# Masking the attention probabilities of four heads with two GpSimd selects in one transformer layer

## The diff under test

The eight tiles `probs` of one head each become two tiles of four heads each (the same bytes). ScalarE still writes one head at a time. GpSimd waits until the four heads of a group have their exponentials, and then masks all four with one select of 128x1024 (both diagonal blocks of each head) and one of 128x512 (the third block), where it ran a 128x256 and a 128x128 select after each head. Its calls for a group stand where the fourth head's were: ahead of L808 (after head 3), L791 (after head 7), and, for the third group, behind L797 to L801, which stay after head 9. TensorE waits for a count per group in place of one per head.

```diff
-        probs = [sb(f"probs{i}", [P, 3 * P], held=phase1) for i in range(NPB)]
+        probs = [sb(f"probs{i}", [P, HG, 3 * P], held=phase1) for i in range(2)]
...
-            def causal(b, j):
-
-
-                J = NH * b + j
-                pool.wait_ge(exp_done, J + 1)
+            def causal(b, g):
+
+
+                pool.wait_ge(exp_done, NH * b + HG * g + HG)
                 settle(pool, pool_passed)
-                pr = probs[j % NPB]
-                d = pr[:, 0:2 * P].rearrange("p (a q) -> p a q", a=2)
+                pr = probs[g % 2]
+                d = pr[:, :, 0:2 * P].rearrange("p h (a q) -> p h a q", a=2)
                 gp.affine_select(out=d, in_=d, compare_op=ALU.is_ge, fill=zero, base=0,
-                                 pattern=[[0, 2], [1, P]], channel_multiplier=-1)
-                e = pr[:, 2 * P:3 * P]
+                                 pattern=[[0, HG], [0, 2], [1, P]], channel_multiplier=-1)
+                e = pr[:, :, 2 * P:3 * P]
                 gp.affine_select(out=e, in_=e, compare_op=ALU.is_ge, fill=zero, base=-1,
-                                 pattern=[[-1, P]], channel_multiplier=1).then_inc(sel_done, 1)
+                                 pattern=[[0, HG], [-1, P]], channel_multiplier=1).then_inc(sel_done, 1)
...
                 for j in range(NH):
-                    if has(n):
-                        causal(n, j)
+                    if has(n) and j % HG == HG - 1:
+                        causal(n, j // HG)
...
-                s.activation(probs[j % NPB][:], ps_s[j % 2][:, P:4 * P], ACT.Exp,
+                s.activation(probs[j // HG % 2][:, j % HG], ps_s[j % 2][:, P:4 * P], ACT.Exp,
                              scale=SM_SCALE).then_inc(exp_done, 1)
...
-                pe.wait_ge(sel_done, NH * b + HG * g + HG)
+                pe.wait_ge(sel_done, G * b + g + 1)
```

More of the change, by code:

```diff
@@ L1163, in values @@
                     q = slice(32 * c, 32 * c + 32)
-                    mm(ps_o[q, 0:T], v_aug[par][:, 0, j, :], probs[j % NPB][:, P:3 * P], start=True,
+                    mm(ps_o[q, 0:T], v_aug[par][:, 0, j, :], probs[g % 2][:, c, P:3 * P], start=True,
                        stop=False, tile_position=(0, 32 * c))
@@ L1168, in values @@
                     q = slice(32 * c, 32 * c + 32)
-                    last = mm(ps_o[q, P:T], v_aug[par][:, 1, j, :], probs[j % NPB][:, 0:P], start=False,
+                    last = mm(ps_o[q, P:T], v_aug[par][:, 1, j, :], probs[g % 2][:, c, 0:P], start=False,
                               stop=True, tile_position=(0, 32 * c))
```

## What the kernel has to compute

```python
q, k, v = (layernorm(x) @ W.T for W in (Wq, Wk, Wv))       # to (B, 256, 16, 8)
q, k = rotary(q), rotary(k)
scores = einsum('bhqd,bhkd->bhqk', q, k) * 8 ** -0.5
mask = (j > i) | (j < i - 127)                             # i: query, j: key
attn = softmax(where(mask, -inf, scores))
x = x + layernorm(attn @ v @ Wo.T + bo)
x = x + layernorm(experts(layernorm(x)))
```

## Where the time went without the edit

| | |
|---|---|
| device time, median of 3 | 944.02 us (lowest 943.74, highest 945.45) |
| profiled execution, its own time | 942.99 us |
| profiled execution, span of the instructions | 941.3 us |
| PE busy | 793.2 us (84%) |
| DVE busy | 783.5 us (83%) |
| ACT busy | 589.6 us (63%) |
| POOL busy | 551.1 us (59%) |
| selects of `probs` on POOL, L818 and L821 | 213.2 us and 149.2 us, 512 of each |

### Its profile

How to read it: one execution, slowest core, us unless ns; L and a number is a source line. 1 busy time by engine, 2 the same in 40 slices (tenths; PEclk the granted TensorE clock), 3 DMA queues, 4 the chain that set the end, 5 groups by cost and what they waited for, 6 DMA issues and landing times.

```text
span 941.3 us, 23514 instructions
## 1 busy us (share of the span) xinstructions
PE 793.2 (84%) x6290; PEld 590.8 (63%) x6290; DVE 783.5 (83%) x2516; ACT 589.6 (63%) x1349; POOL 551.1 (59%) x1345
## 2 busy tenths in 40 slices
PE   1799999889999989999999898999999789996470
PEld 0466766666666666666666666666667367765470
DVE  7778899899989888898999898989886688884681
ACT  1477777777777777777777677777776324341351
POOL 5266666666666566666666666666567137776424
PEclk9999999999999999999999999999999799999595
DMA  9000000000000000000000000000000281111210
GB/s 262 10 1 1 2 1 1 0 0 0 0 0 0 0 0 0 0 0 0 0 0 0 0 0 0 0 0 0 0 1 2 58 257 45 34 45 30 55 52 21
DMA packets 27521, 20.71 MB, mean 22 GB/s; under 512 B 4384, under 2 KB 22560, under 8 KB 27488
## 3 DMA queue, kind: packets, MB, share of 16 engines
q1 hardware_dynamic: 24368, 18.97, 7.0%
q0 software_dynamic: 3120, 1.35, 0.7%
HBM read 11.24 MB, written 9.08 MB: 22 GB/s over the span
## 4 chain that ended last, share of the span: by engine, by line
PE 42%; DVE 18%; issue 16%; ACT 13%; POOL 8%; DMA 1%; DVEq 0%; POOLq 0%; ACTq 0%
PE ps_o L1164 6%; PE ps_a L1140 6%; ACT k_diag L943 6%; PE ps_a L1141 5%; PE ps_w L1105 5%; POOL slot_tok L866 5%; PE ps_w L1098 5%; ACT probs L959 4%; DVE xn L512 4%; PE ps_s L1151 4%; PE ps_s L1152 3%; DVE neg_max L435 3%; PE ps_o L1169 3%; DVE at L512 2%; PE ps_b L1181 2%
## 5 line engine op out<-in xcount | busy, mean ns | idle before, releaser
L818 POOL TENSOR_SCALAR_AFFINE_SELECT probs<-probs 128x256 f32<-128x256 f32 x512 | 213.2, 416 | 258.2 <-ACT probs L959 255.0
L435 DVE TENSOR_REDUCE neg_max<-ps_a 128x2 f32<-128x512 f32 (+1 forms) x384 | 260.7, 686 | 50.1 <-PE ps_a L1141 44.0
L959 ACT ACTIVATE probs<-ps_s 128x384 f32<-128x384 f32 x512 | 245.1, 494 | 69.9 <-PE ps_s L1152 63.9
L1141 PE MATMUL ps_a<-k_diag,qT_max 128*128 128x512 f32 x384 | 224.9, 586 | 0.0
L1151 PE MATMUL ps_s<-qT,k_diag 128*128 128x256 f32 x512 | 181.4, 354 | 6.3 <-ACT probs L959 6.2
L1140 PE MATMUL ps_a<-mask_sb,eye_b 128*128 128x512 bf16 x384 | 150.3, 391 | 8.8 <-ACT qT_max L951 5.2
L821 POOL TENSOR_SCALAR_AFFINE_SELECT probs<-probs 128x128 f32<-128x128 f32 x512 | 149.2, 291 | 0.0
L1152 PE MATMUL ps_s<-qT,k_diag 128*128 128x256 f32 x512 | 143.3, 280 | 0.0
L1151 PEld LDWEIGHTS ps_s<-qT,k_diag 128*128 128x128 f32 x512 | 97.4, 190 | 36.2 <-ACT probs L959 20.6
L1105 PE MATMUL ps_w<-eye_r,aug 128*128 128x128 f32 x768 | 93.0, 252 | 19.7 <-ACT k_diag L943 8.1
L1152 PEld LDWEIGHTS ps_s<-qT,k_diag 128*128 128x128 f32 x512 | 97.3, 190 | 17.3
(11 more groups left out here) (156 smaller groups left out, 1480.3 us busy)
## 6 DMA issues: line engine op xcount, KB each, us to landing
x_dram<-x_sb SPq DMA_DIRECT2D x1, 4096.0 KB, 16.8
out_x<-fin SPq DMA_DIRECT2D x16, 256.0 KB
w_sb<-in_w SPq DMA_DIRECT2D x8, 256.0 KB, 4.2
slot_tok<-lot_tok,lot_slot POOLq DMA_INDIRECT x64
mask_f<-in_masks SPq DMA_DIRECT2D x1, 512.0 KB, 3.7
ow_sb<-in_ow SPq DMA_DIRECT2D x2, 256.0 KB, 4.4
b_sb<-in_b SPq DMA_DIRECT2D x1, 512.0 KB, 4.2
x_sb<-in_x SPq DMA_DIRECT2D x1, 384.0 KB, 3.3
```

Source lines behind the costliest of these rows:

```text
L435: v.tensor_reduce(o, i, AX.X, ALU.max, negate=True).then_inc(max_done, 1)
L818: gp.affine_select(out=d, in_=d, compare_op=ALU.is_ge, fill=zero, base=0, pattern=[[0, 2], [1, P]], channel_multiplier=-1)
L959: s.activation(probs[j % NPB][:], ps_s[j % 2][:, P:4 * P], ACT.Exp, scale=SM_SCALE).then_inc(exp_done, 1)
L1141: mm(bank, q, keys, start=False, stop=True).then_inc(sa_done, 1)
```

## Timing with the edit

Change in run time: +0.98%.

| | before | after |
|---|---|---|
| median, taken together | 944.74 us (943.74 to 946.42, 4 runs) | 954.12 us (953.46 to 955.05, 4 runs) |
| ratio after/before | | 1.0098, 95% interval 1.008 to 1.0117 |
| profiled execution, its own time | 942.99 us | 954.04 us |
| span | 941.3 us | 952.2 us |

What follows compares the result with a forecast made beforehand. No single engine bounds; a chain of waits through TensorE, ScalarE and, around heads 7 to 12, VectorE sets each 22 us step. A loss of 0.35 to 0.6 us on 32 steps, 11 to 19 us, gave 955 us, range 938 to 967.

Steps and rivals of the forecast that it cites:

- 0.35 to 0.6 us on each of 32 steps: Whole kernel: later low parts hold up VectorE and TensorE in every step, 11 to 19 us slower in all; slower 0.66.
- Selects cheaper: GpSimd: about 166 ns of each select is fixed; the pair for four heads takes about 1.8 us, against 4 x 0.7.
- A masked group comes about a microsecond later: GpSimd's selects start only after the fourth exponential, so the masked group is ready about 1.15 us later than before.
- TensorE has slack enough for three of the four groups: TensorE: slack covers the later masked group for three groups; for heads 4 to 7 it is nearly used up.
- The rotary sum moves by about 1.15 us: GpSimd's L791, right behind head 7's selects, moves by about 1.15 us, and with it ScalarE's L934 and the low parts.
- low parts that end 0.6 us later push VectorE, and TensorE behind it: Low parts L797 end about 0.6 us later, stretching VectorE's L512 on xn; VectorE then feeds TensorE's L1203, idle 1.40 us.
- the stretch only changed its victim: VectorE's first stretch, beside GpSimd's rotary sum (L444 took 1.15 us for 16 columns), moves to another operation.
- The gain of 0.9 us from L444: VectorE: the moved addition falls on work it does not stretch, so L444 gives back 0.9 us; part of the faster case.
- the faster outcome: L444 gives back its time and shorter selects disturb VectorE less; at 0.3 us saved per step 934 us; chance 0.22.

## Afterwards

### Why the forecast time was right and its mechanism was not

The forecast was 955 us and slower; 954.1 us was measured. The sign and the size agree, but the sum behind them does not: it put 0.35 to 0.6 us on each of 32 steps, 11 to 19 us, of which 955 us takes the lower end. The loop, 26 of the 32 steps, went from 22.02 to 22.04 us a step, and kernels with single-head selects in the loop showed 22.04 to 22.06 as well. The loss lies in the six other steps, where the same sum allows 2 to 4 us; that it came to the forecast total is luck.

**Main cause.** The changed kernel loses its time at both ends of the pipeline, where the steps lack part of their usual work and GpSimd's selects, or what queues behind them, lie on the chain of waits that ends last. Grouping in the loop alone gave 944.9 us against 944.3 us, a ratio of 1.0003 (0.9989 to 1.0016). Grouping in sequences 0 to 2 alone cost 4.5 us (3.4 to 6.3), in 29 to 31 alone 6.5 us (4.9 to 8.9). Inside the two traces the losses are 3.6 us (from the copy of sequence 2's values to that of sequence 6's) and 4.6 us (from the copy of sequence 31's values to the last products); another 1.7 us of the traces' difference stands ahead of the first grouped select and is not the change's.

**Selects cheaper: right, and worth nothing.** For the two selects of four heads 1.17 and 0.67 us were forecast; they took 1.12 and 0.63 us, and GpSimd's busy time fell by 109 us. All the same GpSimd was idle ahead of its selects 255 us for exponentials before, and 354 us after.

**A masked group comes about a microsecond later: right.** In the last two sequences this makes most of the loss. Work of later sequences between the heads runs out there, and TensorE reaches the values' products before the mask is there. The last six groups' products (two groups of sequence 30, four of 31) span 20.3 us from first start to last, against 16.5 us before, so 3.7 of the 4.6 us of this stage. The chain of waits of the changed kernel in that stage (start us, us, what):

```profile
730.78 0.50 ACT probs L958
731.28 0.02 issue
731.31 0.02 POOLq L115
731.33 0.11 issue
731.44 1.10 POOL probs L817
732.54 0.60 POOL probs L820
733.14 0.04 issue
733.18 0.64 PE ps_o L1163 x8
```

It is 1.90 us from the end of the fourth exponential to the products, all of it on the chain. The forecast had written that TensorE has slack enough for three of the four groups: true in the loop, false here, and this is the first of its steps that failed. TensorE waited 5.0 us for selects in this stage, against 1.4 us before.

**The rotary sum moves by about 1.15 us: right (1.0 us), but the cost is in the early steps.** While sequences 0 to 2 have their heads, the normed tokens for which TensorE waits in every step of the loop (L1202, of the sequence three before) do not exist yet: L1202 first runs at 127.8 us. So TensorE does not stop for VectorE there, and GpSimd's queue comes onto the chain. The changed kernel, from the chain of waits:

```profile
77.19 0.50 ACT probs L958
...
78.91 0.63 POOL probs L820
79.53 1.25 POOL rope L791
80.81 0.63 ACT aug L933
...
81.51 0.73 POOL aug L797
82.24 0.69 POOL aug L799
...
83.52 1.10 POOL probs L817
84.62 0.60 POOL probs L820
85.27 0.64 PE ps_o L1163 x8
```

From head 7's exponential to the third group's products everything runs one behind the other: selects, rotary sum L791, ScalarE's cast of it, low parts L797 to L801, selects. The products come 7.69 us after the step's copy of the values (77.58). In the kernel before they came 6.16 us after it (74.76), with single selects around the low parts:

```profile
76.91 0.40 POOL probs L818
...
78.84 0.39 POOL aug L799
...
80.22 0.41 POOL probs L818
80.62 0.26 POOL probs L821
80.88 0.04 issue
80.92 0.64 PE ps_o L1164 x8
```

With heads 4 to 7 of sequences 0 to 2 grouped and all else single, the stretch of those steps took 87.0 us (one run), against 84.0 us with none grouped and 87.5 us with all; with heads 8 to 11 grouped, 84.1 us (one run). With heads 4 to 7 grouped ScalarE waited 1.6 us a step for the rotary sum, with heads 8 to 11 grouped 0.6 us, as before. So the grouping ahead of the rotary sum is shown to make 3.0 of these 3.6 us. Which part of the queue behind it counts most is open: with the sum moved ahead of the second group's selects, but the low parts still behind them, the stretch took 86.6 us, in a trace with a low granted clock (0.72 from 84 to 90 us).

**The step that failed in the loop: low parts that end 0.6 us later push VectorE, and TensorE behind it, by up to 0.6 us in every step.** The low parts did end 0.56 us later within the step: the second of them ended at 413.23 us, which is 407.76 without the 5.47 us by which this step stands later in the changed kernel's trace, against 407.20 us before. VectorE's L463, which releases TensorE, came 0.02 us later. The forecast took both of VectorE's operations on xn (L512, which writes the normed tokens) to end with the low parts in both kernels. The traces show otherwise. Before, both ended behind them: the first lasted 0.96 us, until 407.38, so 0.18 us past the end of the second low part. After, the first finished at 412.61, when the second low part had just begun (412.49), and only the other stayed behind:

```profile
405.81 0.68 DVE L435 TENSOR_REDUCE neg_max<-ps_a 128x4 f32<-128x512 f32 x1
...
406.42 0.96 DVE L512 TENSOR_SCALAR xn<-x_sb,ln_mv,ln_y 128x128 f32 x1
406.47 0.73 POOL L799 TENSOR_TENSOR aug<-rope,aug 128x256 fp32r<-128x256 f32 x1
...
407.64 0.52 DVE L522 TENSOR_TENSOR x_sb<-x_sb,at 128x256 f32 x1
...
408.26 0.43 DVE L463 TENSOR_TENSOR at<-ps_b,bo_sb 128x256 f32<-128x256 f32 x1
```

```profile
411.93 0.68 DVE L512 TENSOR_SCALAR xn<-x_sb,ln_mv,ln_y 128x128 f32 x1
...
412.53 0.87 DVE L512 TENSOR_SCALAR xn<-x_sb,ln_mv,ln_y 128x128 f32 x1
...
413.23 0.41 DVE L522 TENSOR_TENSOR x_sb<-x_sb,at 128x256 f32 x1
```

The first fence is from the kernel before, with the first operation of the pair; the second is from the changed kernel, with both, the second ending at 413.40 us. The pair took 1.47 us in place of 1.30, in every step of the loop alike, and so ended 0.21 us later within the step, not 0.56. L522 behind it took 0.41 us in place of 0.52 and started sooner behind the pair, which took back all but the 0.02 us. Ahead of the pair it was as forecast, the stretch only changed its victim: L444, the short operation on the row maxima, took 0.56 us in place of 1.15, but L442 ahead of it 0.52 in place of 0.17 and the two L512 on `at` 1.03 in place of 0.73. The gain of 0.9 us from L444 that the forecast gave to its rival, the faster outcome, was 0.59 us and was spent there.

The Trainium skill, "SBUF — State Buffer", section "Who interferes with whom", says that VectorE and GpSimd share one pair of ports, and that where an operation of VectorE needs it too, whichever issues first keeps it for the whole instruction and the other blocks. The trace agrees: the two operations on xn of the changed kernel end 0.08 and 0.17 us after the two additions L797 and L799, and L442 ends at 409.27, after the select that runs until 409.23. Not every operation is held: the reduction L435, which reads PSUM, took its usual 0.68 us beside the addition L797 in the kernel before (405.81 and 405.78). Why the first operation on xn finished behind the first addition in one kernel and only behind the second in the other is not shown.

**What was right in that mechanism.** VectorE's work from the row maxima to L463 lies on the chain of waits of the loop's step in both traces (402.67 to 408.70 us in the kernel before). When the rotary sum was put ahead of the second group's selects, the low parts were over before VectorE came to xn; the pair took 0.59 us, the step fell from 22.04 to 21.51 us, and the kernel took 938.98 us, 0.55% less than before the change. So the change as made gained nothing in the loop: it freed GpSimd but left the sum and the low parts behind the selects, where they stretch VectorE's work on xn no less than before. The moved call shifts the sum, the cast and the low parts together; their shares were not measured apart.

Not settled: by medians the two ends alone sum to 11 us, where the whole change costs 9.4; the intervals are wide enough for both.

### What to carry to other kernels

Fusing small instructions of an engine with idle time saved nothing here by itself; it moves their results later, and everything queued behind them on that engine. Ask it for each stage, and for the first and last steps of a pipeline above all, since the slack that hides a late result in the loop can come from work that those steps lack. When instructions are fused, move the critical ones of the same queue ahead of them: here moving that one call turned 954 us into 939 us, 13 of these 15 us in the loop; the last sequences kept their loss.

### What was not expected of the hardware

A conflict of VectorE and GpSimd is not a sum of overlapping times. A shift of the low parts by 0.56 us moved VectorE's next result by 0.02 us: one short operation got through behind the first of two additions in place of the second, and the operation behind the pair took 0.11 us less.

The granted clock near the start differs between executions of nearly the same work. Before the first grouped select (51.32 us in the changed kernel) it was 0.72 from 38 to 44 us in the trace of the changed kernel and 1.00 in that of before. In both the engine had just been idle twice for VectorE (1.23 and 0.68 us, until 38.53 us). The changed kernel's matmuls ran there at the lower level of 1.2 GHz, for 0.99 us where they take 0.58, and by 50.67 us TensorE stood 1.6 us behind its place in the kernel before. The same 1.7 us showed with no grouped select in the early sequences. How much of it is the clock's is open: with grouped selects in the loop alone the clock was 1.00 from 38 to 42 us, and the copy of sequence 2's values still came 1.1 us later than before. So a difference between two traces has to be looked at for what lies ahead of the first changed instruction.
